# Mixture-of-experts tail: gather eight experts' rows ahead of the first scatter in place of six, with one unread gather before them

## The chip, the cores and the metric

The kernel runs on one core of a Trainium2 chip. A core has five engines that run their own instruction streams and meet at semaphores: TensorE (PE), VectorE (DVE), ScalarE (ACT), GpSimd (POOL) and SyncE (SP), and 16 DMA engines that move data between the main memory and the on-chip memories (SBUF, and PSUM into which TensorE writes). The metric is the device time of one launch in microseconds; lower is better.

## What is computed

The input x has 8 sequences of 512 tokens with 128 features. Two layers follow each other, each behind a layer norm and with a residual. The first is a state-space scan over the tokens, some 575 us of the run. The second, at which the change is made, is a mixture of 16 experts with one expert for each token:

```python
C = (S + E - 1) // E                       # 4096 tokens / 16 experts = 256
gate = jax.nn.softmax(xr @ Wg, axis=-1)
idx = jnp.argmax(gate, axis=1)
onehot = jax.nn.one_hot(idx, E, dtype=jnp.int32)
loc = jnp.sum((jnp.cumsum(onehot, axis=0) - 1) * onehot, axis=1)
valid = loc < C                            # a token past its expert's 256th is dropped
dispatched = jnp.zeros((E, C + 1, d)).at[idx, loc_pad].set(xr)[:, :C]
h = jax.nn.relu(jnp.einsum('ecm,emf->ecf', dispatched, w1))
expert_out = jnp.einsum('ecf,efm->ecm', h, w2)
combined = expert_out[idx, loc] * (gates_s * valid)[:, None]
x = x + combined
```

## The kernel before

The scan works in 9 windows of 60 tokens a sequence (the last has 32). Behind each window the kernel stores, for every token, a row of `rows_d` (256 numbers of 4 bytes: the normalised features for the experts, then the residual), the residual itself into the output, and the 16 logits of the router into `lg_d`. When the last window is through, SyncE loads all logits back (`scr<-lg_d`), and VectorE, with two sets of TensorE matmuls, finds which token stands in each of 16 x 256 slots. `gidx` holds the token of each slot for the gathers (row 0 where a slot is empty), `sidx` the same for the scatters (a number out of bounds where it is empty, so that nothing is written).

The tail by experts is the part around the change. An expert has 256 slots, so CT = 2 tiles of 128 rows. Each engine has its own loop over the 16 experts, in straight code:

- GpSimd (`pool_tail`) issues every gather and every scatter. A gather (L390) is an indirect DMA that brings 128 rows of `rows_d` into `xs`, which lies in the tile `z`; a scatter (L398) is an indirect DMA that writes 128 finished rows of 128 numbers into the output. GpSimd issues them one after another and builds the descriptors of each. It first gathers AHEAD = 6 experts (12 gathers), and then for each expert e waits for `fin_made`, issues the two scatters of e and the two gathers of e + 6. After expert 9 there is nothing left to gather, and only scatters follow.
- TensorE (`pe_tail`) turns the rows of expert e (`turn`, L563, waits for `gathered[e]`), multiplies by w1 (`up`, L575) and by w2 (`down`, L588).
- ScalarE and VectorE move the results of `turn` and `up` out of PSUM, with the relu.
- VectorE (`take_out`, L522) scales the result of `down` by the gate, adds the residual and increments `fin_made`.
- SyncE (`sp_tail`) loads w1 and w2 of expert e + 4 into a ring of four, and at the end waits for all scatters.

In the page's names the output is `out_dram`. Every expert's rows have a place of their own in `xs`, so no gather waits for space. Ahead of the tail GpSimd's last work for the scan is the last window's rsqrt (L883); then it waits for all row stores (`st_x1`) and for `gidx` (`idx_ready`). The row-store of window 7 is preceded by ScalarE's normalisation (L1059, `h2_ready`), and the logits of the last two windows leave PSUM through VectorE's L1444.

Of the kernel before, what the change touches and what calls it, by code (L numbers as in the profile page):

```python
# [10 lines left out]
I32 = mybir.dt.int32  # L11

P = 128
# [4 lines left out]
WIN = SPW * SEG  # L18
# [17 lines left out]
def mamba_moe(nc, x, norm_w, W_in, conv_w, conv_b, W_dt, b_dt, W_B, W_C, A_log, D_param, W_out,  # L36
              residual_scale, Wg, w1, w2, out):
    B, T, DM = x.shape
    DI, NST = A_log.shape
    E, _, F = w1.shape  # L40
    H = DI // P
    RH = NST * B
    ROWS = H * RH
    NSEG = (T + SEG - 1) // SEG
    NWIN = (NSEG + SPW - 1) // SPW
# [5 lines left out]
    CT = CAP // P  # L51
# [6 lines left out]
    NG = len(GRAN)  # L58
# [14 lines left out]
    with ExitStack() as ctx:  # L73
        def sb(name, shape, dt=F32):
            return ctx.enter_context(nc.sbuf_tensor(name, shape, dt))

        def sem(name):
            return ctx.enter_context(nc.semaphore(name))

        def dram(name, shape):  # L80
            return nc.dram_tensor(name, shape, F32, kind="Internal").ap()
# [7 lines left out]
        rows_d = dram("rows_d", (TOK, 2 * DM))  # L89
# [135 lines left out]
        exp_done = sem("exp_done"); bm_done = sem("bm_done"); gscan = sem("gscan")  # L225
# [51 lines left out]
        def take(area, start, *shape):  # L277

            n = 1
            for d in shape:  # L280
                n *= d
            flat = area[:, start:start + n]
            names = "abcd"[:len(shape)]
            pat = " ".join(names)
            sizes = {c: d for c, d in zip(names, shape)}
            return (flat if len(shape) == 1 else flat.rearrange(f"p ({pat}) -> p {pat}", **sizes)), start + n

        WR = 4
        AHEAD = 6
        LOK = 8  # L290
        o = 0
        xs, o = take(z, o, E, CT, 2 * DM)
# [53 lines left out]
        totp = bst2[:].rearrange("p i c -> p (i c)")[:, 0:E]  # L346
        sidx = sb("sidx", [P, NS], I32)
        gidx = sb("gidx", [P, NS], I32)
        PRE, SLOTS, GATES = 0, 6, 7

        ld_lg = sem("ld_lg")
# [1 line left out]
        ld_w2 = [sem(f"ld_w2{k}") for k in range(WR)]  # L353
        iol_ready = sem("iol_ready"); full_ready = sem("full_ready")
        gathered = [sem(f"gathered{k}") for k in range(E)]
        scattered = sem("scattered")
        rt = sem("rt"); em_ready = sem("em_ready"); ex_done = sem("ex_done")
        tot_ready = sem("tot_ready"); pre_mm = sem("pre_mm"); pre_read = sem("pre_read")
        hi_ready = sem("hi_ready"); lo_ready = sem("lo_ready"); places_in = sem("places_in")
# [25 lines left out]
        def pool_tail(pool):  # L385
            def gather(e):

                for t in range(CT):
                    i = CT * e + t
                    pool.indirect_dma_start(xs[:, e, t, :], None, rows_d,  # L390
                                            bass.IndirectOffsetOnAxis(ap=gidx[:, i:i + 1], axis=0),
                                            bounds_check=TOK - 1, oob_is_err=False).then_inc(gathered[e], 16)

            def scatter(e):

                for t in range(CT):
                    i = CT * e + t
                    pool.indirect_dma_start(outr, bass.IndirectOffsetOnAxis(ap=sidx[:, i:i + 1], axis=0),  # L398
                                            xs[:, e, t, DM:2 * DM], None,
                                            bounds_check=TOK - 1, oob_is_err=False).then_inc(scattered, 16)  # L400

            pool.wait_ge(st_x1, 96 * NWIN)
            pool.wait_ge(idx_ready, 1)
            for e in range(AHEAD):
                gather(e)
            pool.wait_ge(idx_ready, 2)
            for e in range(E):
                pool.wait_ge(fin_made, e + 1)
                scatter(e)
                if e + AHEAD < E:  # L410
                    gather(e + AHEAD)

# [358 lines left out]
        def _(pool):  # L771
# [9 lines left out]
            def ln_pool(v, part):  # L781
                if part == 0:
                    pool.wait_ge(ln_stat, v + 1)
                    at_least(pool, xx_made, v)
                    at_least(pool, xn_ready, v)
                n = [(0, 2, 3, 4)[part]]

                def step(ins):
                    n[0] += 1
                    ins.then_inc(ln_small, 1)  # L790
                    pool.wait_ge(ln_small, LNK * (v - 1) + n[0])

                if part == 0:
                    step(pool.tensor_tensor(lnp[:, 6:8, :], mv[:, :, 1].unsqueeze(1).to_broadcast([P, 2, TILES]),
                                            eps2[:], ALU.add))
                    step(pool.tensor_tensor(nmean, mv[:, :, 0], minus4[:], ALU.mult))
                elif part < 3:
                    step(pool.tensor_tensor(lnp[:, part - 1, :], lnp[:, part + 5, :], neghalf_e[:], ALU.pow))  # L798
                else:
                    step(pool.tensor_tensor(lnp[:, 2:4, :], nmean.unsqueeze(1).to_broadcast([P, 2, TILES]),  # L800
                                            lnp[:, 0:2, :], ALU.mult))
                    step(pool.tensor_tensor(a1, lnp[:, 0, :], ones4[:], ALU.add))
# [93 lines left out]
                               pattern=[[1, P]], channel_multiplier=-1).then_inc(const_pool, 1)  # L896
            pool.iota(iota_i[:], [[1, P]], base=0, channel_multiplier=0).then_inc(const_pool, 1)
            pool.iota(sidx[:], [[0, NT]], base=NT, channel_multiplier=NT).then_inc(const_pool, 1)
            for part in range(4):
                ln_pool(1, part)  # L900
            pool.wait_ge(pre_done, 1 + H)
# [33 lines left out]
            out_pool(NWIN - 2)  # L935
            root_last()
            pool_tail(pool)

        @block.scalar
# [978 lines left out]
```

## Time and profile before

| | us |
|---|---|
| median of 3 runs (lowest, highest) | 697.07 (696.28, 697.87) |
| the profiled execution, its own time | 697.41 |
| its span in the trace | 695.6 |
| GpSimd busy in the span | 580.6 (83%) |
| TensorE busy in the span | 613.1 (88%) |
| VectorE busy | 556.2 (80%) |
| ScalarE busy | 520.0 (75%) |

The shares hold for the whole span, of which the scan is over four fifths. The tail has limits of its own, so it is read from the timeline: each row there is one instruction (or a few merged ones) with its start, its duration, the engine, the line and in brackets how long the engine had stood idle before it and what released it. "issue" as a releaser means that the engine waited for nothing that the profile shows.

### The profile page before, as it was taken

What the parts mean: (1) busy time and instruction counts of PE and PEld (TensorE: products, weight loads), DVE (VectorE), ACT (ScalarE), POOL (GpSimd) and SP (SyncE); (2) the same over time, 40 slices, a digit from 0 to 9 for tenths busy, and PEclk for the clock granted to TensorE, in tenths of its full rate; (3) what the DMA queues carried; (4) which work ended last, traced back from release to release, by engine and by line L of the source; (5) the groups of instructions that cost most, each with busy time, mean ns of one, the idle gap of its engine ahead of it and who ended that gap; (6) DMA issues with size and microseconds to landing.
All of it is one profiled execution on the core that took longest, in us unless ns stands there. A gap on an engine that the chain in (4) does not pass through costs nothing.

```text
span 695.6 us, 12853 instructions
## 1 busy us (share of the span) xinstructions
PE 613.1 (88%) x4108; PEld 476.9 (69%) x4108; DVE 556.2 (80%) x891; ACT 520.0 (75%) x1011; POOL 580.6 (83%) x411
## 2 busy tenths in 40 slices
PE   8689999999899999989999998999989893699774
PEld 6237676767668677767767776777867782589673
DVE  5558899999999999999999999999988985613221
ACT  3699989999999999999999999999968612112120
POOL 5178999999999999999999999998889961267775
PEclk9889999999999999999999999999999997599997
DMA  4251533236145423714442362334135205346541
GB/s 101 82 150 63 168 100 129 64 116 206 59 149 158 126 72 98 217 68 149 131 142 57 111 194 95 119 95 155 58 109 173 79 2 126 100 128 205 183 145 32
DMA packets 59977, 81.95 MB, mean 118 GB/s; under 512 B 14829, under 2 KB 40722, under 8 KB 59910
## 3 DMA queue, kind: packets, MB, share of 16 engines
q1 hardware_dynamic: 56400, 74.79, 34.4%
q0 software_dynamic: 2560, 6.08, 2.9%
q8 instruction: 33, 0.54, 0.3%
q10 hardware_dynamic: 950, 0.27, 0.2%
q14 instruction: 34, 0.28, 0.1%
HBM read 69.61 MB, written 11.72 MB: 117 GB/s over the span
## 4 chain that ended last, share of the span: by engine, by line
POOL 60%; issue 22%; PE 9%; DVE 4%; DMA 3%; POOLq 1%; ACTq 0%; SPq 0%; ACT 0%; DVEq 0%
POOL h L837 29%; POOL h L851 19%; POOL u L824 3%; PE ps L588 3%; PE ps L575 2%; POOL fac L866 1%; DMA z<-rows_d,gidx 1%; POOL out_dram L398 1%; POOL z L390 1%; POOL lnp L798 1%; POOL rstd L873 1%; PE ps L1636 1%; PE ps L555 1%; POOL cq L861 1%; DMA b0b<-b_d 1%
## 5 line engine op out<-in xcount | busy, mean ns | idle before, releaser
L1360 DVE TENSOR_TENSOR_SCAN h<-ps,h 128x902 f32<-128x902 f32 x204 | 319.9, 1609 | 20.8 <-ACT ps L977 12.0
L837 POOL TENSOR_TENSOR h<-u,scr 128x1280 f32<-128x1280 f32 x104 | 283.5, 2742 | 2.4
L1752 PEld LDWEIGHTS ps<-h,ident 128*128 128x128 f32 x1632 | 224.6, 190 | 21.8 <-issue 17.3
L1752 PE MATMUL ps<-h,ident 128*128 128x160 f32 x1632 | 231.0, 300 | 1.1 <-issue 0.8
L1086 ACT ACTIVATE z<-dtb,asc 128x240 f32<-128x240 f32 (+3 forms) x432 | 201.5, 536 | 0.1
L977 ACT ACTIVATE ps<-z 128x820 f32<-128x820 f32 (+1 forms) x208 | 138.0, 688 | 22.6 <-DVE h L1360 18.9
L851 POOL TENSOR_TENSOR h<-h,scr 128x1280 f32<-128x1280 f32 (+1 forms) x52 | 138.0, 2654 | 0.6 <-DVE h L1376 0.6
L1411 DVE TENSOR_TENSOR h<-h,ps 128x640 f32<-128x640 f32 (+1 forms) x155 | 87.9, 578 | 0.5 <-issue 0.2
L1636 PE MATMUL ps<-xnT,wT 128*128 128x488 f32 x144 | 70.8, 602 | 0.0
L987 ACT ACTIVATE sqb<-h 128x208 f32<-128x208 f32 x102 | 44.9, 442 | 26.2 <-DVE h L1360 23.5
L390 POOL DMA_INDIRECT z<-rows_d,gidx x32 | 33.3, 1041 | 34.8 <-DVE gidx L496 25.4
L1724 PEld LDWEIGHTS ps<-sqb,sel 128*8 128x8 f32 x832 | 28.4, 90 | 44.4 <-ACT sqb L987 34.8
L1724 PE MATMUL ps<-sqb,sel 128*8 128x33 f32 x832 | 35.1, 195 | 25.9 <-ACT sqb L987 16.2
L424 ACT COPY h<-ps 128x256 f32<-128x256 f32 x16 | 6.0, 373 | 60.1 <-PE ps L563 60.1
L866 POOL TENSOR_TENSOR fac<-s,neghalf_e 8x1 f32<-8x1 f32 x52 | 27.5, 529 | 26.3 <-DVE s L1328 25.6
L398 POOL DMA_INDIRECT out_dram<-z,sidx x32 | 31.9, 998 | 12.6 <-issue 7.9
L1730 PEld LDWEIGHTS ps<-ident,fac 8*128 8x128 f32 x104 | 15.4, 184 | 38.2 <-POOL fac L866 38.0
L1334 DVE SCALAR_TENSOR_TENSOR h<-ps,h 128x256 f32<-128x256 f32 x52 | 32.0, 616 | 10.1 <-PE ps L1730 9.6
L513 DVE TENSOR_SCALAR h<-ps 128x512 f32<-128x512 f32 x16 | 11.1, 692 | 34.4 <-PE ps L575 34.4
L1636 PEld LDWEIGHTS ps<-xnT,wT 128*128 128x128 f32 x144 | 25.8, 194 | 14.7 <-issue 12.9
L1655 PE MATMUL ps<-xc,wT 128*128 128x488 f32 x72 | 35.8, 622 | 0.0
L824 POOL TENSOR_TENSOR u<-dtb,xc 128x488 f32<-128x488 f32 x18 | 22.2, 1234 | 15.6 <-DVE h L1490 15.6
(201 smaller groups left out, 810.6 us busy)
## 6 DMA issues: line engine op xcount, KB each, us to landing
scr<-b_d SPq DMA_DIRECT2D x52, 640.0 KB, 4.8
scr<-c_d SPq DMA_DIRECT2D x52, 320.0 KB, 4.4
z<-in_L_ffn_w_dram SPq DMA_DIRECT2D x32, 256.0 KB, 3.2
xx_d<-xx SPq DMA_DIRECT2D x8, 256.0 KB, 2.0
xxr<-xx_d SPq DMA_DIRECT2D x8, 256.0 KB, 2.6
rows_d<-h2b SPq DMA_DIRECT2D x16, 120.0 KB, 2.1
rows_d<-xxr SPq DMA_DIRECT2D x16, 120.0 KB, 2.2
out_dram<-xxr SPq DMA_DIRECT2D x16, 120.0 KB, 2.5
```

What stands on the lines that cost most here:

```text
L390: pool.indirect_dma_start(xs[:, e, t, :], None, rows_d, bass.IndirectOffsetOnAxis(ap=gidx[:, i:i + 1], axis=0), bounds_check=TOK - 1, oob_ ...
L824: pool.tensor_tensor(u[:, v % 2, hf, :], dtb[:, v % 2, hf, :], xc[:, v % 3, hf, :], ALU.mult).then_inc(u_done, 1)
L837: pool.tensor_tensor(hr[:, hf * RH:(hf + 1) * RH, 1:SLOT].rearrange("p (n b) t -> p n b t", b=B), us.unsqueeze(1).to_broadcast([P, NST, B, ...
L851: pool.tensor_tensor(m, m, cc4[:, S % RING, :].rearrange("p (r t) -> p r t", t=SEG)[:, :, 0:n] .unsqueeze(1).to_broadcast([P, H, NP * B, n ...
L977: act.activation(region(G)[:, 0:(r1 - r0) * SLOT].rearrange("p (r c) -> p r c", c=SLOT)[:, :, 1:1 + n], zall[:, r0:r1, SEG * s:SEG * s + n ...
L987: act.activation(sq_r[:, r0 // B:r1 // B, :], rows(h, S % RING)[:, r0:r1, SEG].rearrange("p (r b) -> p r b", b=B), ACT.Square).then_inc(sq ...
L1086: act.activation(zrow[:, k, :, t0:t1], dtb[:, v % 2, hf, :].rearrange("p (b c) -> p b c", b=B)[:, :, 1 + t0:1 + t1], ACT.Tanh, scale=asc[: ...
L1360: dve.tensor_tensor_scan(hs, region(G)[:, 0:(r1 - r0) * SLOT], hs, 0.0, ALU.mult, ALU.add).then_inc(gscan, 1)
L1411: dve.tensor_tensor(m, m, ps[:, bk, c0:c0 + (n1 - n0) * BS].rearrange("p (r t) -> p r t", t=SEG)[:, :, 0:n] .unsqueeze(1).to_broadcast([P, ...
L1636: ins = pe.matmul(bankc((PA, PB)[hf]), wT[:, hf * TAPS + k, :], xnT[:, :, k:k + COLS], start=False, stop=(k == TAPS - 1))
L1724: ins = pe.matmul(ps[0:B, YB, NCOL:NCOL + SQC], sel[:, b, :], sq_b[:, b, :], start=(b == 0), stop=(b == B - 1))
L1752: pe.matmul(ps[:, YB, 0:H * BS], ident[:], hr[:, :, n * B:(n + 1) * B, 0:SEG], start=(n == 0), stop=False)
```

## The change

Two edits, both on GpSimd's stream. AHEAD goes from 6 to 8: sixteen gathers in place of twelve stand ahead of the first scatter, and the loop then alternates until expert 7 rather than expert 9, so that sixteen scatters in place of twelve stand at the end. The number of gathers and scatters for the experts stays at 32 and 32. And one more indirect DMA is added right behind the scan's last GpSimd instruction: it reads row 0 of `rows_d` 128 times into the place in `xs` that expert 15's second gather fills later, nobody reads it, and GpSimd waits for its landing before it goes on to the waits that stood there before. Its 128 indices are zeros that a new small iota writes at the start of the kernel.

```diff
-        AHEAD = 6
+        AHEAD = 8
@@
+        row0 = sb("row0", [P, 1], I32)
@@
-        scattered = sem("scattered")
+        scattered = sem("scattered"); row0_ready = sem("row0_ready"); first_gather = sem("first_gather")
@@ pool_tail
+            pool.wait_ge(exp_done, NG * NSEG)
+            pool.wait_ge(row0_ready, 1)
+            pool.wait_ge(h2_ready, NWIN - 1)
+            pool.indirect_dma_start(xs[:, E - 1, CT - 1, :], None, rows_d[0:WIN * (NWIN - 2)],
+                                    bass.IndirectOffsetOnAxis(ap=row0[:, 0:1], axis=0),
+                                    bounds_check=WIN * (NWIN - 2) - 1, oob_is_err=False).then_inc(first_gather, 16)
+            pool.wait_ge(first_gather, 16)
             pool.wait_ge(st_x1, 96 * NWIN)
             pool.wait_ge(idx_ready, 1)
             for e in range(AHEAD):
@@ gpsimd, constants
             pool.iota(sidx[:], [[0, NT]], base=NT, channel_multiplier=NT).then_inc(const_pool, 1)
+            pool.iota(row0[:], [[0, 1]], base=0, channel_multiplier=0).then_inc(row0_ready, 1)
```

The order on GpSimd at the head of the tail. `z` holds `xs`; `waits` names the semaphores. Before:

```order
L883 TENSOR_TENSOR lnp<-ve,neghalf_e 128x4 [waits last_root]
L390 DMA z<-rows_d,gidx 128x256 [waits idx_ready,st_x1]
L390 DMA z<-rows_d,gidx 128x256 x11
L398 DMA out_dram<-z,sidx 4096x128 [waits fin_made,idx_ready]
L398 DMA out_dram<-z,sidx 4096x128
L390 DMA z<-rows_d,gidx 128x256 x2
```

And after, with the same three kinds of instruction at lines 891, 391 and 399, and the new one at line 406:

```order
L891 TENSOR_TENSOR lnp<-ve,neghalf_e 128x4 [waits last_root]
L406 DMA z<-rows_d,row 128x256 [waits h2_ready,row0_ready,exp_done]
L391 DMA z<-rows_d,gidx 128x256 [waits idx_ready,st_x1,first_gather]
L391 DMA z<-rows_d,gidx 128x256 x15
L399 DMA out_dram<-z,sidx 4096x128 [waits fin_made,idx_ready]
L399 DMA out_dram<-z,sidx 4096x128
L391 DMA z<-rows_d,gidx 128x256 x2
```

Four gathers have moved ahead of the first scatter, and one instruction with a wait on its own landing stands ahead of all. The streams of the other engines keep their instructions and their order.

## Rows read from the trace of the kernel before

**Rows 1.** Page: the chain's shares, two groups, one DMA queue (packets, MB, share).

```profile
POOL 60%; issue 22%; PE 9%; DVE 4%; DMA 3%; POOLq 1%; ACTq 0%; SPq 0%; ACT 0%; DVEq 0%
...
L398 POOL DMA_INDIRECT out_dram<-z,sidx x32 | 31.9, 998 | 12.6 <-issue 7.9
...
q0 software_dynamic: 2560, 6.08, 2.9%
```

**Rows 2.** Timeline of GpSimd, 602 to 628 us: start, duration, operation, idle before.

```profile
602.79 1.26 POOL L390 DMA_INDIRECT z<-rows_d,gidx  x1 [25.39 <-DVE gidx L496]
604.36 1.52 POOL L390 DMA_INDIRECT z<-rows_d,gidx  x1 [0.30 <-issue]
606.18 0.99 POOL L390 DMA_INDIRECT z<-rows_d,gidx  x1 [0.30 <-issue]
...
617.91 1.00 POOL L390 DMA_INDIRECT z<-rows_d,gidx  x1 [0.30 <-issue]
621.22 1.02 POOL L398 DMA_INDIRECT out_dram<-z,sidx  x1 [2.31 <-DVE z L522]
...
625.19 1.01 POOL L390 DMA_INDIRECT z<-rows_d,gidx  x1 [0.30 <-issue]
627.28 1.02 POOL L398 DMA_INDIRECT out_dram<-z,sidx  x1 [1.08 <-DVE z L522]
```

**Rows 3.** Timeline of GpSimd, 673 to 690 us.

```profile
673.57 1.01 POOL L390 DMA_INDIRECT z<-rows_d,gidx  x1 [0.30 <-issue]
674.89 1.02 POOL L398 DMA_INDIRECT out_dram<-z,sidx  x1 [0.31 <-issue]
676.22 0.99 POOL L398 DMA_INDIRECT out_dram<-z,sidx  x1 [0.31 <-issue]
...
689.10 0.98 POOL L398 DMA_INDIRECT out_dram<-z,sidx  x1 [0.30 <-issue]
```

**Rows 4.** Timeline of VectorE: the last step of experts 1, 2 and 15.

```profile
625.85 0.61 DVE L522 SCALAR_TENSOR_TENSOR z<-ps,scr,z 128x128 f32<-128x128 f32 x2 [1.09 <-PE ps L588]
...
629.58 0.61 DVE L522 SCALAR_TENSOR_TENSOR z<-ps,scr,z 128x128 f32<-128x128 f32 x2 [1.09 <-PE ps L588]
...
685.62 0.61 DVE L522 SCALAR_TENSOR_TENSOR z<-ps,scr,z 128x128 f32<-128x128 f32 x2 [1.18 <-PE ps L588]
```

**Rows 5.** Timeline of VectorE: gate products while GpSimd gathers, and one alike before.

```profile
595.33 0.69 DVE L486 TENSOR_TENSOR h<-z,scr 128x1024 bf16<-128x1024 bf16 x1
...
603.26 0.69 DVE L505 TENSOR_TENSOR h<-h,scr 128x1024 bf16<-128x1024 bf16 x1
...
604.31 0.69 DVE L505 TENSOR_TENSOR h<-h,scr 128x1024 bf16<-128x1024 bf16 x1
...
605.13 0.69 DVE L505 TENSOR_TENSOR h<-h,scr 128x1024 bf16<-128x1024 bf16 x1
```

**Rows 6.** Timeline before the routing: ScalarE's last normalisation of window 7, GpSimd's last instruction.

```profile
575.50 1.65 ACT L1059 ACTIVATE h2b<-xxr,nbias,rstd 128x128 f32<-128x128 f32 x4 [8.22 <-POOL nbias L875]
...
576.39 1.01 POOL L883 TENSOR_TENSOR lnp<-ve,neghalf_e 128x4 f32<-128x4 f32 x1
```

**Rows 7.** Landing times of the gathers of line L390, in us.

```profile
DMA to landing us min/median/max: 2.7/3.1/4.1
```

**Rows 8.** Chain of waits, 576 to 604 us: start, duration, piece.

```profile
577.43 1.13 DVE xnb L1435 x4
...
580.27 0.61 DVE z L459
...
582.47 1.49 DMA lg_d<-thx
```

**Rows 9.** DMA view, 577 to 584 us: tenths busy in 40 slices, then GB/s.

```profile
DMA  0000016889989998879878986210450620302200
GB/s 0 0 0 0 0 35 173 196 179 252 228 190 252 243 214 208 217 199 240 205 202 234 220 225 193 70 32 9 43 45 0 64 24 10 37 0 24 23 0 0
```

**Rows 10.** Timeline of GpSimd at the start, where the iota goes.

```profile
12.67 0.22 POOL L898 IOTA sidx<- 128x32 int32 x1
14.36 0.20 POOL L794 TENSOR_TENSOR lnp<-mv,eps 128x8 f32<-128x8 f32 x1 [1.48 <-DVE mv L1263]
```

## The prediction

> **What bounds the kernel now.** I start from the page's chain of waits, which gives GpSimd 60% and "issue" 22% [rows 1]. The change touches only the tail, so the next view is GpSimd's timeline from 602 us on. From the first gather at 602.79 to the last scatter at 689.10 [rows 2, 3] it issues 64 indirect DMAs, each about 1.0 us long with 0.3 us ahead of it marked "issue". That is a chain by itself: GpSimd waits for somebody else in only two visible places, 2.31 us ahead of the first scatter and 1.08 us ahead of the third, both for VectorE's last step of an expert (L522) [rows 2]. The group of scatters shows 12.6 us of idle time before its instructions, but 7.9 of it is "issue", the fixed step between two of them, and no wait [rows 1]. So GpSimd is the bound of the tail wherever it isn't waiting, and the time before is: start of the chain, plus 64 steps, plus two gaps, plus what follows the last scatter.
>
> The steps, all start to start: gather to gather (617.91 - 606.18)/9 = 1.303 us; gather to scatter 674.89 - 673.57 = 1.32; a full block of two scatters and two gathers (674.89 - 627.28)/9 = 5.290; scatter to scatter (689.10 - 676.22)/10 = 1.288 [rows 2, 3].
>
> Is anything else close to being the bound? The end of the chain says so at first sight: expert 15 is finished at 685.62 + 0.61 = 686.23 [rows 4], and its first scatter starts a step ahead of 689.10, at 687.8. But TensorE is that late because it waits for gathers. Where it doesn't wait, experts follow each other at 629.58 - 625.85 = 3.73 us [rows 4], against the 5.29 us of GpSimd's block. TensorE is faster; it is fed too late.
>
> **Edit 1, AHEAD from 6 to 8: the gaps.** Four gathers stand where GpSimd now waits. The first gap is 621.22 - 617.91 - 1.32 = 1.99 us, the second 627.28 - 625.19 - 1.32 = 0.77 us, in sum 2.76 [rows 2]. After the change the first scatter comes four gather steps behind the 12th gather's successor: 617.91 + 4 x 1.303 + 1.32 = 624.4, and the result it needs is there by 621.2, 3.2 us earlier. The third scatter comes a block later, at 629.7, and needs the result whose scatter could start at 627.28 before: 2.5 us of slack. From there the slack grows by 5.29 - 3.73 = 1.56 us with each expert. Both gaps go, and nothing is late next at this place.
>
> **The mix of steps.** Two blocks of 5.290 are replaced by four gather steps and four scatter steps: 10.58 against 4 x 1.303 + 4 x 1.288 = 10.36. That is another 0.22 us, small but it comes out of the same rows [rows 2, 3].
>
> **Edit 1 at the end.** Sixteen scatters now stand in a row. The last one moves to 689.10 - 2.76 - 0.22 = 686.1, and the first scatter of expert 15 to 684.8. TensorE must have kept up. At 3.73 us an expert from expert 1's end at 626.46, expert 15 ends at 626.46 + 14 x 3.73 = 678.7, and with 0.82 us from there to a scatter (626.46 to 627.28 for expert 1 [rows 2, 4]) it could be scattered at 679.5, 5.3 us ahead of need. This holds if gathers don't make TensorE wait. Expert 15's second gather starts seven blocks, two scatter steps and one gather step behind 624.4, at 665.4, and lands in 3.1 us as a rule and 4.1 at most [rows 7], by 669.5. TensorE could use it from about 668.8 on (before, the gather of 673.57 landed at about 676.3, and expert 15 was finished 9.9 us later, at 686.23; I take the same 9.9 off 678.7). A wait of some 0.7 us is possible there, and 5.3 us are there to lose. So what hides TensorE is this slack, and the term is zero. What follows the last scatter (its landing, the end of the program) is the same work as before, and I leave it as it is.
>
> **Edit 2, the gather of row 0.** What could it bring? The first gather takes 1.26 us and the second 1.52, where the third takes 0.99 [rows 2]. The steps behind them are 1.57 and 1.82 us against 1.303, so 0.27 + 0.52 = 0.79 us are lost there. Two readings are possible. Either a first indirect DMA is slow because it is the first, and then an idle-time gather takes that over and 0.79 us are won. Or these two are slow for what VectorE does beside them. VectorE's three gate products run at 603.26, 604.31 and 605.13 [rows 5]. One of them lies within the first gather, two lie within the second, and the extra is 0.27 for the one and 0.52 for the two: 0.26 each. The third gather has none and is as short as the rest. A cold start would hardly make the second slower than the first. I take the second reading, value 0, and keep 0.79 as the other end. From the end of `gidx` to the first start there may be 0.1 us more in it, since the wait for the first scatter took 0.82 to 0.92 us and this one about 1.0; I take none.
>
> The trace shows the gathers stretched and the products not: each is 0.69 us, as the alike one at 595.33 with GpSimd idle [rows 5]. The Trainium skill, page "SBUF — State Buffer", section "Who interferes with whom", says that a VectorE instruction with two SBUF inputs contends with a GpSimd instruction that reads SBUF, and that the one that issues first holds the shared ports while the other waits to the end. The first half fits the stretched gathers and speaks for value 0; the second half doesn't, since the product at 603.26 started inside a gather and was not held.
>
> What does it cost? The new DMA waits for ScalarE's L1059, which ends at 575.50 + 1.65 = 577.15, and stands behind GpSimd's own L883, which ends at 577.40 [rows 6], so it starts at about 578.0. It lands by 578.0 + 4.1 = 582.1 [rows 7]. Behind its wait on GpSimd are queued only the real gathers, which can't start before 602.79 [rows 2]. The cover is 20.7 us and the wait costs nothing. Its bytes do meet others: from 578 to 581.5 the DMA engines are eight to nine tenths busy at about 220 GB/s with the row stores of window 7 [rows 9]. 128 rows of 1 KB are 131 KB, 0.6 us of that rate. Behind them in time come the last logits, whose landing is on the chain of waits at 582.47 to 583.96 [rows 8]. The engines fall idle at 581.5 [rows 9], so with 0.6 us more they are through at 582.1, ahead of 582.47. Bounds 0 to 0.6; I take 0.1, since the last store comes just behind. The iota is no longer than the 0.22 us of the larger one beside it, and 1.48 us of waiting follow [rows 10]: zero. Below zero neither can go, since nothing waits for them.
>
> **The sum.** -2.76 - 0.22 + 0.1 = -2.9 us. Against the profiled execution's own time of 697.41 that gives 694.5; this execution was 0.3 us above the median of the runs, 697.07, so the median should be at 694.2.
>
> **The rivals.**
>
> Rival A, the first gather is cold: 0.79 us and perhaps 0.1 more go as well, 693.3. For it: two slow gathers at the very start. Against it: the second is the slower, and the count of products fits.
>
> Rival B, the logits come late. GpSimd's new instruction lies at 578.0 to 579.3, where VectorE is on the chain (L1435 until 578.56, then constants until L459 at 580.27 to 580.88, and the logits copies behind it) [rows 8]. If VectorE lost the length of the gather there, 1.0 us, or if the DMA engines lost the 0.6 us, everything behind would shift: 694.8 to 695.2. Against it: VectorE's products lost nothing beside a gather [rows 5]. By the Trainium skill ("SBUF — State Buffer", "Who interferes with whom") VectorE's tensor_scalar and cast can enter a two-port mode and would be held by a GpSimd instruction that had started first. By that rule the cost here is up to the 1.0 us of a gather; no row of this trace shows VectorE held.
>
> Rival C, GpSimd waits again. TensorE, or the result of an expert, becomes late where I gave it slack, for instance because 16 gathers, the scatters and the weight loads crowd the DMA engines. To eat the whole gain it has to lose more than 2.5 us by expert 1 or more than 5.3 us by expert 15. Then the gaps come back elsewhere, 696.0 to 697.1. TensorE's steady 3.73 us speak against it.
>
> Rival D, slower. GpSimd now waits for a landing ahead of all gathers. If 128 reads of one row took turns, each of the 16 DMA engines doing its eight rows one after another at the price of a whole landing of 4.1 us [rows 7], it would land after 32.8 us, 12.1 us behind its cover of 20.7 us: 694.2 + 12.1 = 706.3. It decides from a landing of 20.7 us on, and the kernel is slower than before from 23.6. Against it: gathers already read row 0 for every empty slot. There are such slots: queue q0 moved 6.08 MB [rows 1], where 32 full gathers (4.19) and 32 full scatters (2.10) would make 6.29, so some 400 of the 4096 slots are empty, and the longest landing is 4.1.
>
> That the change does nothing of what it says is ruled out by the order of the instructions; that its second edit does nothing useful is my forecast.
>
> **How the numbers follow.** Forecast 60%, A 17%, B 12%, C 8%, D 3%. About 0.2% (1.4 us) is what a measurement of this kernel can tell from no change. The forecast, A and most of B (10 of 12) lie below 695.7: faster 0.87. C and the rest of B: same 0.10. D: slower 0.03. The range reaches from A less the spread of the runs (0.4 us) to the far end of B plus it: 692.9 to 695.6. It leaves out C and D.
>
> **What would show each step right or wrong.** In GpSimd's timeline of the changed kernel: no idle time but 0.3 "issue" ahead of any scatter, and 83.3 us from the first gather's start to the last scatter's start in place of 86.31. The first two gathers still 1.26 and 1.52 long (A: both near 1.0). One gather at 578 us, landing by 582.1 (D: landing beyond 600). The chain through `lg_d` unchanged, with the first gather at 602.8 (B: at 603.4 or later). TensorE without waits for gathers of the last experts, and expert 15's L522 near 679 to 680 rather than 685.62. The forecast fails if GpSimd's steps themselves get longer, since all 64 of them stand in one chain: 0.05 us on each would take back the whole gain.

## The result: 694.35 us, and the profile after

| | before | after |
|---|---|---|
| median of 14 runs (us) | 697.15 | 694.35 |
| lowest and highest | 693.87, 698.77 | 691.42, 695.95 |
| ratio, with its 95% interval | | 0.9962 (0.9948 to 0.9977) |
| the profiled execution | 697.41 | 695.95 |
| its span | 695.6 | 694.2 |

The kernel became 2.8 us faster, between 1.6 and 3.6 by the interval, where 2.9 had been forecast. The two profiled executions differ by only 1.5 us. The one of after is 1.6 us above the median of its kernel, and the timeline shows where: VectorE's last normalisation, with which the change's stretch begins, starts at 577.43 us before and at 579.13 after. The scan ahead of it is the same code but for one iota. Among the nine further kernels of this study, which have that scan too, the same row starts between 574.81 and 579.00. So executions differ by some 4 us in the scan, more than the change is worth, and times from the span's start don't compare.

I therefore measure the **tail**, from the start of that normalisation (`xnb`) to the start of the last scatter, in three pieces: the logits path (start of `xnb` to the end of `gidx`), from there to the first gather, and from the first gather's start to the last scatter's.

Timeline of the changed kernel, GpSimd (lines 406, 391 and 399 are the gather of row 0, the gathers and the scatters) and the one row of VectorE:

```profile
579.13 1.12 DVE L1444 TENSOR_SCALAR xnb<-xx,mv,lnp 128x128 f32<-128x128 f32 x4 [1.40 <-POOL lnp L891]
...
579.85 1.28 POOL L406 DMA_INDIRECT z<-rows_d,row  x1 [0.76 <-issue]
604.62 1.00 POOL L391 DMA_INDIRECT z<-rows_d,gidx  x1 [23.49 <-DVE gidx L504]
605.93 0.99 POOL L391 DMA_INDIRECT z<-rows_d,gidx  x1 [0.30 <-issue]
607.23 1.40 POOL L391 DMA_INDIRECT z<-rows_d,gidx  x1 [0.30 <-issue]
608.94 1.00 POOL L391 DMA_INDIRECT z<-rows_d,gidx  x1 [0.30 <-issue]
...
624.57 1.00 POOL L391 DMA_INDIRECT z<-rows_d,gidx  x1 [0.30 <-issue]
625.88 1.02 POOL L399 DMA_INDIRECT out_dram<-z,sidx  x1 [0.30 <-issue]
627.21 0.99 POOL L399 DMA_INDIRECT out_dram<-z,sidx  x1 [0.31 <-issue]
628.50 1.04 POOL L391 DMA_INDIRECT z<-rows_d,gidx  x1 [0.30 <-DVE z L530]
629.85 1.01 POOL L391 DMA_INDIRECT z<-rows_d,gidx  x1 [0.30 <-issue]
631.17 1.02 POOL L399 DMA_INDIRECT out_dram<-z,sidx  x1 [0.30 <-issue]
...
687.56 0.98 POOL L399 DMA_INDIRECT out_dram<-z,sidx  x1 [0.30 <-issue]
```

The brackets tell it. Before, 2.31 and 1.08 us of idle time stood ahead of the first and the third scatter [rows 2]. Now no scatter has more than 0.31 us ahead of it. (A row at 0.30 that names VectorE waited no longer than the others; the name is only that of the last event.) Two smaller things differ too: the first gather is 1.00 us long where it was 1.26, and the third, not the second, is the long one.

| piece (us) | before | after | difference |
|---|---|---|---|
| logits path | 24.38 | 24.62 | +0.24 |
| end of gidx to first gather | 0.98 | 0.87 | -0.11 |
| first gather to last scatter | 86.31 | 82.94 | -3.37 |
| tail | 111.67 | 108.43 | -3.24 |

The rest is alike: behind the last scatter's start 6.5 us of span follow before and 6.6 after.

TensorE is hardly fed late any more. Before, the turns of seven experts in the second half of the tail waited 0.2 to 2.6 us for their gathers. Timeline of TensorE before, the longest of these waits and the last:

```profile
661.86 0.44 PE L563 MATMUL ps<-ident,z 128*128 128x128 f32 x2 [2.64 <-DMA z<-rows_d,gidx]
...
676.33 0.44 PE L563 MATMUL ps<-ident,z 128*128 128x128 f32 x2 [1.30 <-DMA z<-rows_d,gidx]
```

Timeline of TensorE and VectorE, changed kernel, the only two waits for gathers that are left and the last step of expert 15:

```profile
665.43 0.44 PE L571 MATMUL ps<-ident,z 128*128 128x128 f32 x2 [0.30 <-DMA z<-rows_d,gidx]
...
669.77 0.44 PE L571 MATMUL ps<-ident,z 128*128 128x128 f32 x2 [0.39 <-DMA z<-rows_d,gidx]
...
679.06 0.61 DVE L530 SCALAR_TENSOR_TENSOR z<-ps,scr,z 128x128 f32<-128x128 f32 x2 [1.18 <-PE ps L596]
```

Expert 15 is finished at 679.7, some 75 us behind the first gather where it was 83 [rows 2, 4], and its first scatter goes out at 686.27.

### The profile page after: what moved, and what is told of

It reads as the page before. It is cut to its first block, busy times and chain, and to the rows that moved or that the text cites. A ratio compares the mean times of both kernels' runs of the same rounds, so it can differ in the third digit from the quotient of the medians.

```text
span 694.2 us, 12857 instructions
## 1 busy us (share of the span) xinstructions
PE 616.3 (89%) x4108; PEld 481.0 (69%) x4108; DVE 556.5 (80%) x891; ACT 520.1 (75%) x1011; POOL 581.5 (84%) x413
## 4 chain that ended last, share of the span: by engine, by line
POOL 59%; issue 21%; PE 11%; DVE 4%; DMA 1%; ACT 1%; POOLq 1%; ACTq 0%; SPq 0%; DVEq 0%
POOL h L845 30%; POOL h L859 19%; POOL u L832 3%; PE ps L596 3%; PE ps L583 3%; POOL out_dram L399 1%; POOL fac L874 1%; POOL lnp L806 1%; POOL rstd L881 1%; PE ps L1645 1%; PE ps L603 1%; POOL cq L869 1%; PE ps L563 1%; PE ps L556 1%; POOLq L33 1%
## 5 line engine op out<-in xcount | busy, mean ns | idle before, releaser
L391 POOL DMA_INDIRECT z<-rows_d,gidx x32 | 32.8, 1026 | 32.9 <-DVE gidx L504 23.5
L596 PEld LDWEIGHTS ps<-z,h 128*128 128x128 f32 x256 | 32.5, 201 | 0.7
```

What stands on the lines that cost most here:

```text
L596: ins = pe.matmul(ps[:, 6 + q, t * P:(t + 1) * P], hTs[:, q, c, t * P:(t + 1) * P], w2s[:, e % WR, c, :], start=(c == 0), stop=(c == FC - 1))
```

## Experiments

In the table the tail and its pieces come from one profiled execution of each kernel, the total as the ratio of its timed runs to those of the kernel before taken beside them.

| kernel | AHEAD | gather of row 0 | path | to gather | gather to scatter | tail | total, ratio (interval) |
|---|---|---|---|---|---|---|---|
| before | 6 | no | 24.38 | 0.98 | 86.31 | 111.67 | |
| after | 8 | yes | 24.62 | 0.87 | 82.94 | 108.43 | 0.9962 (0.9948 to 0.9977) |
| e1 | 8 | no | 24.32 | 0.96 | 83.06 | 108.34 | 0.9956 (0.9939 to 0.9973) |
| e2 | 6 | yes | 24.64 | 0.88 | 86.43 | 111.95 | 0.9995 (0.9978 to 1.0012) |
| e3 | 16 | yes | 24.56 | 0.88 | 81.94 | 107.38 | 0.9950 (0.9924 to 0.9977) |
| e4 | 6, products late | no | 24.29 | 0.96 | 87.16 | 112.41 | one run |
| e5 | 8 | held | 24.92 | 0.88 | 82.91 | 108.71 | one run |
| e6 | 16 | held | 24.75 | 0.88 | 82.04 | 107.67 | 0.9943 (0.9927 to 0.9959) |
| e7 | 7 | no | 24.58 | 0.96 | 83.86 | 109.40 | one run |
| e9 | 16 | held, 16 rows | 24.30 | 0.89 | 81.97 | 107.16 | 0.9925 (0.9903 to 0.9947) |
| e10 | 16 | no | 24.44 | 0.98 | 82.25 | 107.67 | 0.9931 (0.9912 to 0.9950) |

### e1 and e2: each edit alone

```diff
# e1, on the kernel before
-        AHEAD = 6
+        AHEAD = 8
# e2, on the changed kernel
-        AHEAD = 8
+        AHEAD = 6
```

> AHEAD 8 without the gather of row 0. My measure is the tail: from the start of VectorE's last normalisation (xnb) to the start of the last scatter, 111.67 us before and 108.43 in the changed kernel (-3.24). The forecast's theory (the edit of AHEAD carries nearly all, the gather of row 0 little): tail 108.6 to 108.9, total about 2.9 us under before; the first gather 1.26 us long as before, since it is the first indirect DMA of the program; the logits path (from xnb to the end of gidx) back at 24.38 us from 24.62. Rival (the two edits need each other, or the gather of row 0 brought most): tail 110 us or more.

> The gather of row 0 with AHEAD 6. Theory: the two gaps ahead of scatters return (about 2.3 us ahead of the first and 1.1 ahead of the third). The first gather comes 0.1 us sooner after gidx and is 1.00 us long in place of 1.26, but that only lengthens the first gap, and the logits path is 0.2 us longer: tail 111.7 to 111.9 us, total as before. Rival (the gather of row 0 is worth its 0.4 us at the first gather in full): tail 111.3.

The edit of AHEAD alone gives a tail of 108.34 us, 0.3 below what was expected and 0.09 below that of both edits together; its total is 0.9956 of before. The gather of row 0 alone gives 111.95 and a total that can't be told from before. So the whole gain is AHEAD's. In e2 the gaps stand where they stood, and the second is longer by the 0.37 us that the first three gathers no longer lose:

```profile
621.03 1.02 POOL L399 DMA_INDIRECT out_dram<-z,sidx  x1 [2.31 <-DVE z L530]
...
627.46 1.02 POOL L399 DMA_INDIRECT out_dram<-z,sidx  x1 [1.45 <-DVE z L530]
```

(Timeline of GpSimd in e2.) The rival, that the gather of row 0 is worth its 0.4 us in full, fell: with AHEAD 6 GpSimd only waits longer. The 0.12 us by which e2 is longer from gather to scatter is a small gap of 0.15 us near the end, ahead of the scatter at 685.55, for which the trace names nobody. The tail of 111.95 lies just above the 111.7 to 111.9 expected.

### e4: is the first gather slow because it is the first?

```diff
# on the kernel before, in VectorE's routing, ahead of the sum for the gates
+            dve.wait_ge(gathered[0], 16 * CT)
             dve.wait_ge(ex_done, 1)
```

> The kernel before, with VectorE's gate products (L505, with what leads to them) held back until expert 0's two gathers have landed. It tells the two readings of the slow first gathers apart. If the first is slow because it is the first: 1.26 us again with nothing beside it. If VectorE's work beside it makes it slow: 1.00. The second (1.52 before) should be 0.99 by both, since only a product in progress at its start can hold it; if it is still 1.5, both readings fall. A gather that starts while a product is in progress should be longer by what is left of the product less 0.12 us (0.41 in the changed kernel, 0.52 before).

Timeline of e4, GpSimd and VectorE:

```profile
602.11 1.26 POOL L390 DMA_INDIRECT z<-rows_d,gidx  x1 [25.29 <-DVE gidx L496]
603.67 1.00 POOL L390 DMA_INDIRECT z<-rows_d,gidx  x1 [0.30 <-issue]
604.98 0.99 POOL L390 DMA_INDIRECT z<-rows_d,gidx  x1 [0.30 <-issue]
...
609.96 0.69 DVE L506 TENSOR_TENSOR h<-h,scr 128x1024 bf16<-128x1024 bf16 x1
610.19 1.33 POOL L390 DMA_INDIRECT z<-rows_d,gidx  x1 [0.30 <-issue]
...
611.82 1.00 POOL L390 DMA_INDIRECT z<-rows_d,gidx  x1 [0.30 <-issue]
```

With no product anywhere near, the first gather is 1.26 us long again. So the forecast's reading was wrong for the first gather: it is slow because it is the first. The second is now 1.00, and the long one is the seventh, which started while a product ran. So the reading was right for the second, but not as the forecast counted it. How many products lie within a gather doesn't count: the products within e4's fifth and sixth gathers, and within the first two of the changed kernel, cost them nothing. What the long ones have in common is a product in progress when they start. Timeline of e1, where two gathers met products in two ways:

```profile
601.87 0.69 DVE L505 TENSOR_TENSOR h<-h,scr 128x1024 bf16<-128x1024 bf16 x1
602.92 0.75 DVE L505 TENSOR_TENSOR h<-h,scr 128x1024 bf16<-128x1024 bf16 x1
602.95 1.00 POOL L390 DMA_INDIRECT z<-rows_d,gidx  x1 [0.30 <-issue]
603.97 0.69 DVE L505 TENSOR_TENSOR h<-h,scr 128x1024 bf16<-128x1024 bf16 x1
604.25 1.27 POOL L390 DMA_INDIRECT z<-rows_d,gidx  x1 [0.30 <-issue]
```

| gather that starts in a product | product left (us) | longer than 1.00 by | left less 0.12 |
|---|---|---|---|
| before, second (604.36, product until 605.00) [rows 2, 5] | 0.64 | 0.52 | 0.52 |
| after, third (607.23, product until 607.76) | 0.53 | 0.40 | 0.41 |
| e1, third (604.25, until 604.66) | 0.41 | 0.27 | 0.29 |
| e4, seventh (610.19, until 610.65) | 0.46 | 0.33 | 0.34 |

The gather loses what is left of the product less 0.12 us, as if it waited for the product's end. The seven other traces have one such gather each, and all agree within 0.02 us. A product that starts well within a gather loses nothing (601.87 in e1). There is an exception: a product that started 0.03 us ahead of a gather took 0.75 us in place of 0.69, and the gather lost nothing (e1; e7 and e10 show the same). Before, a product that started 0.05 us ahead of one held it [rows 2, 5]. What decides between the two isn't shown.

The Trainium skill, page "SBUF — State Buffer", section "Who interferes with whom", says that the one that starts first holds the shared ports and the other waits to the end. The four gathers agree with it; the product of 601.87, 0.69 us long inside a gather of 1.26, does not. Nor does the product of 602.92, which started first and was the longer by 0.06 us.

### e5, e6 and e9: what the gather of row 0 costs

```diff
# e5, on the changed kernel; e6 the same with AHEAD = 16
-            pool.wait_ge(h2_ready, NWIN - 1)
+            pool.wait_ge(lg_ready, NWIN)
# e9, on e6
-            pool.indirect_dma_start(xs[:, E - 1, CT - 1, :], None, rows_d[0:WIN * (NWIN - 2)],
-                                    bass.IndirectOffsetOnAxis(ap=row0[:, 0:1], axis=0),
+            pool.indirect_dma_start(xs[0:16, E - 1, CT - 1, :], None, rows_d[0:WIN * (NWIN - 2)],
+                                    bass.IndirectOffsetOnAxis(ap=row0[0:16, 0:1], axis=0),
```

> The changed kernel with its gather of row 0 held until the last logits have left PSUM (lg_ready), so that it no longer lies beside VectorE's normalisation and constants. Theory (a gather in progress holds VectorE's cast of iota, 0.39 us in place of 0.17, and that is what makes the logits path 24.6 us in place of 24.3 to 24.4): cast 0.17 us, logits path 24.3 to 24.4, the first gather still 1.00 us and 0.88 behind gidx. Rival (it is the DMA traffic of the gather that costs, by then beside the load of the logits): path 24.6 or more.

Timeline of VectorE and GpSimd in the changed kernel, where the gather of row 0 lies:

```profile
579.85 1.28 POOL L406 DMA_INDIRECT z<-rows_d,row  x1 [0.76 <-issue]
...
580.76 0.39 DVE L459 CAST scr<-iota_i 128x128 f32<-128x128 int32 x1
```

The same cast before:

```profile
579.07 0.17 DVE L451 CAST scr<-iota_i 128x128 f32<-128x128 int32 x1
```

The cast of 128 numbers takes 0.39 us; before and in e5 it takes 0.17, and VectorE's instructions behind it, up to the copies of the logits, are late by the 0.22 us. It ends at 581.15, 0.02 us behind the gather, and in e2 and e3 it also ends within 0.02 us of it. So here VectorE was held by a gather in progress, which the forecast had set at nothing. In e5 the cast is short again, but the path is not 24.3: it is 24.92, because the load of the logits became slow. Chain of waits of e5, then of e9:

```profile
582.20 1.49 DMA lg_d<-thx
583.70 3.42 DMA scr<-lg_d
```

```profile
582.00 1.49 DMA lg_d<-thx
583.51 2.80 DMA scr<-lg_d
```

> All 32 gathers ahead of the first scatter and the gather of row 0 held until the last logits are out. If both small terms add up: tail (start of xnb to start of the last scatter) 107.38 - 0.25 = 107.1 us, give or take 0.3 for which gather meets a gate product; total some 4.3 us below before, ratio 0.994. Rival: the gather of row 0 slows the load of the logits and gives nothing: tail 107.4 or more.

e6 shows the same: load 3.10 us, path 24.75, tail 107.67 where 107.1 was hoped for. The gather held back to this place gave nothing; the rival's number came.

> All 32 gathers first, and the unread gather both held until the last logits are out and cut to 16 of its 128 rows, so 16 KB in place of 131 KB. It tells why the held gather of 128 rows made the load of the logits longer (3.42 and 3.10 us where the other kernels show 2.75 to 2.86). If its bytes did: load back at 2.75 to 2.9, logits path 24.3 to 24.4, first gather still 1.00 us and 0.88 behind gidx, tail 107.0 to 107.2. If any gather beside the load costs: load 3.1 or more, path 24.7. If the first real gather is slow again (1.26), a gather of 16 rows doesn't take the first-time cost over.

With 16 rows in place of 128 everything came as it should if the size of the gather were the cost: load 2.80, path 24.30, first gather 1.03 us long and 0.89 behind `gidx`, tail 107.16. So 131 KB of unread rows beside a load on the path cost 0.3 to 0.6 us, 16 KB nothing, and 16 rows take the first-time cost over nearly as well as 128. Each figure is one trace, and whether the bytes cost or the number of rows isn't told apart, since both shrank.

### e7: are eight needed?

```diff
# on the kernel before
-        AHEAD = 6
+        AHEAD = 7
```

> AHEAD 7, no gather of row 0. By the arithmetic of the gaps 14 gathers are just enough: first scatter 18.8 us behind the first gather with its result there 1.1 us sooner, the third scatter a block later, at 24.1 us, when its result can be scattered at 24.1 as well. So no gap or one of up to 0.1 us, and one block more than with AHEAD 8 (+0.11): tail 108.4 to 108.6. Rival (there is a cost of the early scatters that the arithmetic lacks, and 8 are needed): tail 109 or more.

Timeline of e7, GpSimd and VectorE:

```profile
619.12 1.02 POOL L398 DMA_INDIRECT out_dram<-z,sidx  x1 [0.31 <-issue]
...
623.70 0.61 DVE L522 SCALAR_TENSOR_TENSOR z<-ps,scr,z 128x128 f32<-128x128 f32 x2 [1.09 <-PE ps L588]
625.13 1.02 POOL L398 DMA_INDIRECT out_dram<-z,sidx  x1 [1.02 <-DVE z L522]
```

The first scatter came as the arithmetic said, 18.77 us behind the first gather. The third had a gap of 1.02 - 0.30 = 0.72 us, so the expectation of at most 0.1 fell. The rival's number came (109.40), but not by its mechanism: the arithmetic is right to 0.01 us once it gets the right time for expert 1, whose result stood 23.96 us behind the first gather and not 23.28 as in e1 (23.96 + 0.82 - 24.06 = 0.72). That time wanders between the profiled executions, from 22.68 in e3 to 24.02 in e6, and the reason is in TensorE's rows. First e7, then e3, the second product of expert 0 and the first of expert 1:

```profile
613.28 3.64 PE L588 MATMUL ps<-z,h 128*128 128x128 f32 x16
616.71 2.47 PE L575 MATMUL ps<-h,z 128*128 128x256 f32 x8
```

```profile
617.16 3.11 PE L596 MATMUL ps<-z,h 128*128 128x128 f32 x16
620.11 1.89 PE L583 MATMUL ps<-h,z 128*128 128x256 f32 x8
```

Windows of e7, then of e3, at the same distance behind the first gather (busy us of PE, PEld, DVE, ACT, POOL, then the granted clock, DMA share, GB/s):

```profile
613.35:617.35 4.00, 4.00 (x19) 3.91 (x19) 0.58 (x3) 0.00 (x0) 3.08 (x4) 0.50 0.35 100
```

```profile
617.44:621.44 4.00, 4.00 (x23) 3.85 (x23) 0.81 (x3) 0.00 (x0) 3.08 (x4) 0.74 0.37 99
```

The granted clock is at its lower level (0.50, 1.2 GHz) for all of this window in e7 and for about half of it in e3. It falls while the 32 bf16 matmuls with 96 columns for the gates still run: in e7 at 611.0, with these matmuls at 607.93 to 613.45, and in e3 at 616.1, with them at 611.81 to 617.34. It comes back at 617.8 in e7 and at 619.5 in e3. The two rows above are longer by 0.53 and 0.58 us in e7, which is 1.1 of the 1.3 us between the two kernels; the other 0.2 us lies ahead of them.

Of the ten traces with the gates' products in their place (all but e4), five have the stretch of low clock as long as e7's (the changed kernel, e2, e6, e7, e10), and five as short as e3's (before, e1, e3, e5, e9). By the arithmetic of e7, AHEAD 7 would leave a gap of 0.5 to 0.9 us in each of the first five and of at most 0.2 in the others; that is an estimate from the time of expert 1 in each trace. AHEAD 8 has room for both. So the last two gathers of the change pay in about half of these executions, and the trace of before is of the half in which they would hardly pay.

### e3 and e10: all gathers first

```diff
# e3, on the changed kernel
-        AHEAD = 8
+        AHEAD = 16
# e10, on the kernel before
-        AHEAD = 6
+        AHEAD = 16
```

> All 32 gathers ahead of the first scatter, with the gather of row 0. Theory (GpSimd's steps alone count): eight blocks of 5.290 us become 16 gather steps of 1.303 and 16 scatter steps of 1.288, so 0.86 us less than in the changed kernel: from the first gather's start to the last scatter's 82.1 us in place of 82.94, tail 107.6. Expert 15 (finished at some 679) is needed about 683. Rival (TensorE or the landings become the bound when the scatters come 2.58 us an expert at the end): idle time ahead of the last scatters and a tail of 108.4 or more.

> All 32 gathers first, no gather of row 0 at all. If the gather of row 0 gives and takes the same (0.35 us at the first gather against 0.2 to 0.3 on the logits path): tail 107.3 to 107.6 us, within 0.2 of the 107.38 measured with it, total about 4 us below before. If it is worth its 0.35 us in full: tail 107.7 or more.

In e3 the steps from the first gather to the last scatter sum to 81.94 us, 1.00 less than in the changed kernel, which is 0.14 more of a gain than the mix of steps had promised. No scatter waited; expert 15's last step (L530) started at 676.59, 8.5 us ahead of its scatter. The totals of e3 and of the changed kernel (0.9950 and 0.9962) don't tell the two apart, so this 1 us rests on the traces. e10, without the gather of row 0, has a tail of 107.67, and e3 has 107.38: between what the two theories said. The unread gather of 128 rows, at its place in the changed kernel, is worth between -0.1 us (e1 against after) and 0.3 us (e3 against e10), no more than the logits path wanders by itself (24.29 to 24.58 in kernels without it).

The lowest total is e9's with 692.28 us, 0.9925 of before (0.9903 to 0.9947). It can't be told from e10 (0.9931) or e6 (0.9943); its tail is shorter than e10's by 0.5 us, in one trace of each.

## Why the prediction was right

Point by point, by its own steps.

- **What bounds the tail.** GpSimd's chain of 64 indirect DMAs, with two gaps. Right: taking the gaps away gave the gain, and e3 and e10 moved with nothing but the mix of steps.
- **The gaps and the mix, -2.98 us.** e1 is the clean test: 86.31 - 83.06 = 3.25. Of that, 0.25 is the meeting of gathers and products (a second gather longer by 0.52 before, a third by 0.27 in e1). The rest is 3.00.
- **Slack at the third scatter, given as 2.5 us.** Measured 1.9 in the changed kernel: the result stood at 628.46 and its scatter could have started 0.82 us later, at 629.28, where it started at 631.17. The 2.5 was worked out from one execution, with the short stretch of low clock. In others expert 1 comes up to 0.35 us later than in the trace of before, and up to 1.0 sooner; e7 shows what happens with 2.6 us less.
- **TensorE at the end.** Forecast: a possible wait of 0.7 us, 5.3 us to lose, expert 15 ready 75.9 us behind the first gather. Measured: waits of 0.30 and 0.39, ready after 75.0.
- **The first two gathers, value 0.** Wrong in the step "A cold start would hardly make the second slower than the first", and in the count of products behind it: the product of 604.31 doesn't lie within the second gather but starts 0.05 us ahead of it [rows 2, 5]. There were two causes, one for each: the first is slow because it is the first (0.26 us, and 0.1 us of a later start), the second because a product was in progress at its start. The change won the first part, 0.37 us, and of the second 0.12 by chance (0.52 against 0.40).
- **The cost of the row 0 gather, taken as 0.1.** Mis-sized, and by another mechanism than the one priced: the logits path is 0.24 us longer, of it 0.22 through VectorE's cast held by the gather. The forecast had argued from the products [rows 5] that VectorE loses nothing. Its landing took 4.7 us, where at most 4.1 had been taken, with 20 us to spare.
- **The sum.** Forecast -2.9, measured -2.8 in the medians and -3.24 in the tail of the traces. The tail gained some 0.35 us more than forecast: 0.37 at the first gather and 0.12 by the chance meeting, less the 0.14 by which the row 0 gather cost more than the 0.1 taken for it. So the main term was right, and the small ones offset each other only in part. That the medians came within 0.1 us of the forecast is luck, since their interval, 1.6 to 3.6 us, can't tell 2.9 from 3.2.
- **The rivals.** A was right in its mechanism, for half of its price. B was right in its mechanism for a quarter of its price. Its sign, a first gather at 603.4 or later, came (604.62), but 1.7 us of that is the scan's; from `xnb` to the first gather the two traces differ by 0.13 us. C did not happen with eight; with seven one gap of 0.72 us came. D was far off, with a landing of 4.7 us. Its price was also worked out wrong, since 20.7 us is what is left behind a landing of 4.1, and D counts from the start of the gather. From 578.0 to 602.79 there are 24.8 us, so a landing of 32.8 us would have cost 8.0 us (702.2 and not 706.3), and the kernel would be slower than before from 27.7 us on, not 23.6.

## What to carry to other kernels

When one engine issues a chain of fixed steps, read its gaps and its steps first: gap less step is what can be won, and the slack behind it must be held against how the other engines' times wander between executions, not against one trace: here half of ten traces had TensorE's clock low for twice as long as the trace from which the forecast was made. A first-time cost can be moved into idle time with a small dummy, but its place and bytes matter: beside another engine's work on the path, or beside a load on it, a full-size dummy gave back more than half of what it had won, or all of it. And two slow instructions side by side needn't share a cause; an experiment that moved the neighbour's work away told in one run what the trace alone had made plausible both ways.

## What the runs showed of the hardware that was not expected

- The first indirect DMA of the program takes 1.26 to 1.30 us on GpSimd where later ones take 1.00. Where it is the first gather behind `gidx`, it starts 0.96 to 0.98 us behind it; a gather in the same place that isn't the first starts 0.87 to 0.89 behind. One of 16 rows, 20 us ahead, takes this over.
- A gather that starts while VectorE multiplies two SBUF tensors (0.69 us) is longer by what is left of that less 0.12 us, in each of the eleven traces. In three of them (e1, e7, e10) another product, begun 0.03 to 0.04 us ahead of a gather, didn't hold it, but took 0.75 to 0.77 us itself. The other way round, a product begun within a gather kept its 0.69 us, but a cast of 128 numbers within the gather of row 0 took 0.38 or 0.39 in place of 0.17 and ended with the gather, in three traces. Why the one is held and the other not stays open.
- Executions of the same scan code differ by 4 us in the start of the tail. The granted clock falls to 0.50 around the gates' matmuls in all of them, in five traces for as long as in e3 (616.1 to 619.5) and in six, e4 among them, for as long as in e7 (611.0 to 617.8).
